# A decoder layer's expert tiles: probabilities by a small DMA, tanh one slot earlier, the last group's tiles overlapped

## Chip, cores and metric
One core of one Trainium2 chip. The metric is the device time of the whole kernel in microseconds (us), median over runs.

## What is computed
One decoder layer over 32 sequences of 128 tokens, width 512, fp32: a selective state-space scan with 64 states, a cross attention with 16 heads, and a mixture of experts, each followed by a layer norm. The change touches the last part, which is, per token row x:

```python
top_val, top_idx = top_k(x @ router_w, 2)               # of 8 experts
probs[t, top_idx] = sigmoid(top_val)
gu = (probs[t, e] * x) @ gate_up_w[e]                    # 512 -> 2*256
h = silu(gate) * up
out = shared(x) + sum_e h @ down_w[e]                    # 256 -> 512
```

## The kernel before
The 32 sequences are worked in 8 groups of 4. A group has a scan and then a stretch of projections, attention, norms and routing. In the scan, for each of 64 states and each of four 128-channel chunks (a slot), ACT makes the decay by an exponential (`dA`, L801) and the scaled input of the next state (`v_tok`, L841), PE turns `v_tok` into PSUM (`turn_v`, L562), DVE runs the recurrence (`hs`, L1136), POOL multiplies by c (`hC`, L1327) and PE adds that to the output in PSUM (`add_y`, L551). The rows of c come by DMA, four states ahead.

For the experts, POOL writes each token's row (512 values of x and 8 halved probabilities, so 520 columns, `ROW`) twice into `xs_dram`, sorted by expert (L1308). They are worked in 15 tiles of 128 rows, each of one expert (`owner_i` tells SP which; `tile_owner` reads it). The tiles of group i-1 are spread over the scan of group i: 5 rounds of 3 tiles, 16 slots (4 states) to a tile. Within a tile (`tile_slot` of each engine, the slot number is s):

- PE: s=1 turns the rows `xg` (L510), s=4 to 7 gate-and-up (L471), s=12 turns h (L479), s=14 and 15 down (L488), all in PSUM bank 7.
- DVE: s=1 copies the turned rows (L1035), s=5 the sum `p_half` (L1038), s=9 the two products of the gate (`glu`, L1018 and L1021), s=15 copies the result to `yo` (L1045).
- ACT: s=11 tanh (L774), which is scaled by `p_half`, s=14 copies the turned h (L779).
- POOL: `pick_p` (L1311 to L1318) multiplies a tile's 8 probability columns by a mask `owner` of the tile's expert; DVE's sum over the 8 then gives the one probability per row.
- SP: the loads of rows, weights (1 MB gate-and-up in three buffers, 512 KB down in one) and the store of the result, between the loads of c, on one queue in program order.

The waits are semaphores with counted values. An engine's instructions run in the written order, so a wait holds whatever is behind it.

The last group's tiles have no scan to lie beside. They run after everything else, by the same `tile_slot` functions with nothing between (L761 to L764, L961 to L964, L1276 to L1279, `tail_tile` L423 on SP, `pick_p` on POOL). Then POOL fetches the rows back (`fetch_rows`), DVE adds and norms them, and the last output is stored. On PE such a tile is rows, gate-and-up, h, down, one after the other in the same bank:

```python
with pe.Fori(0, ROUNDS) as r:
    for q in range(TPR):
        for s in range(16):
            tile_slot(GROUPS - 1, r, q, s)
```

Of the kernel before, what the change touches and what calls it, by code (L numbers as in the profile page):

```python
# [15 lines left out]
P = 128  # L16
B = 32
GB = 4
# [6 lines left out]
E = 8  # L25
# [21 lines left out]
def decoder_layer_kernel(nc, a, out):  # L47
    ctx = ExitStack()
    with ctx:
# [56 lines left out]
        slot = sb("slot", [P, 2 * GB], I32)  # L106
        owner = sb("owner", [P, TILES + 1, E])
        owner_f = sb("owner_f", [P, TILES + 1])
# [3 lines left out]
        first_tile = sb("first_tile", [P, E])  # L112
        p_own = sb("p_own", [P, E])
        p_half = sb("p_half", [P, 1])

# [27 lines left out]
        ao_q = pbc  # L143
        yo = pbc
        x1 = x1p[:, :, 0:D]
        xT = [x2T[:, :, q * P:(q + 1) * P] for q in range(TPR)]
# [73 lines left out]
        d_taken = sem("d_taken")  # L220
        ys_out = sem("ys_out")
        xg_in = [sem(f"xg_in{q}") for q in range(TPR)]
        xt_ready = sem("xt_ready")
        xT_done = sem("xT_done")
        p_picked = sem("p_picked")
        owner_done = sem("owner_done")
        ph_done = sem("ph_done")
        m_done = sem("m_done")
# [55 lines left out]
        def _(sp):  # L284
# [17 lines left out]
            def load_rows(tile, q):  # L302

                sp.dma_start(xg[:, q, :], xs_dram.rearrange("(t p) d -> t p d", p=P)[tile]).then_inc(xg_in[q], 16)

            def tile_owner(tile):

                return sp.value_load(owner_i[0:1, bass.ds(tile, 1)], min_val=1, max_val=E)
# [20 lines left out]
            def head(i, ffn):  # L329

                u0 = (i - 1) * UNITS
                for n in range(HN):
                    next_c(i, n, n, c_dram[n + AHEAD])
                    if ffn and n == 0:
                        sp.wait_ge(xs_out, 16 * 2 * GB * i)
                        load_rows(0, 0)
                    if ffn and n == 0:
                        e = tile_owner(0)
                        sp.wait_ge(acc_done, 3 * i)
                        load_gu(0, e)  # L340

            def round_(i, r, ffn, last):

                u0 = (i - 1) * UNITS + GB
                t0 = (i - 1) * (TILES + 1)
                for j in range(RN):
                    n = HN + r * RN + j
                    q = j // AHEAD
                    tile = r * TPR + q
                    if not (last and j >= RN - AHEAD):  # L350
                        next_c(i, n, j, c_next[r, j])
                    if ffn and j % 4 == 0:
# [70 lines left out]
            def tail_tile(r, q, more):  # L423

                tile = r * TPR + q
                e = tile_owner(tile)
                sp.wait_ge(d_ready, u0 + tile + 1)
                load_down(e)
                if more:
                    load_rows(tile + 1, (q + 1) % TPR)  # L430
                    e = tile_owner(tile + 1)
                    sp.wait_ge(gu_ready, u0 + tile)
                    load_gu((q + 1) % TPR, e)
                sp.wait_ge(d_taken, t0 + tile + 2)
                sp.dma_start(ys_dram.rearrange("(t p) d -> t p d", p=P)[tile], yo[:, :]).then_inc(ys_out, 16)

            with sp.Fori(0, ROUNDS - 1) as r:
                for q in range(TPR):
                    tail_tile(r, q, True)
            for q in range(TPR):  # L440
                tail_tile(ROUNDS - 1, q, q < TPR - 1)
            sp.wait_ge(x_in, 16 * GROUPS)
# [6 lines left out]
        def _(pe):  # L449
# [309 lines left out]
            for s in range(16):  # L759
                shared_slot(GROUPS - 1, s)  # L760
            with pe.Fori(0, ROUNDS) as r:  # L761
                for q in range(TPR):
                    for s in range(16):
                        tile_slot(GROUPS - 1, r, q, s)  # L764


        @block.scalar
        def _(act):
# [7 lines left out]
            def copy_h(u, k_bank):  # L776
# [3 lines left out]
                       ACT.Copy).then_inc(hT_done, 1)  # L780

            def tile_slot(g, r, q, s):
# [176 lines left out]
            for s in range(16):  # L959
                shared_slot(GROUPS - 1, s)  # L960
            with act.Fori(0, ROUNDS) as r:  # L961
                for q in range(TPR):
                    for s in range(16):
                        tile_slot(GROUPS - 1, r, q, s)  # L964


        @block.vector
        def _(dve):
# [61 lines left out]
            def tile_slot(g, r, q, s):  # L1030

                t, u = g * TILES + r * TPR + q, g * UNITS + GB + r * TPR + q
                if s == 1:
                    dve.wait_ge(xt_ready, t + 1)
                    v.tensor_copy(xT[q], bank(7).rearrange("p (k t) -> p k t", k=DC)).then_inc(xT_done, 1)  # L1035
                if s == 5:
                    dve.wait_ge(p_picked, t + 1)
                    v.tensor_reduce(p_half[:, :], p_own[:, :], AX.X, ALU.add).then_inc(ph_done, 1)  # L1038
                if s == 9:
                    dve.wait_ge(ph_done, t + 1)  # L1040
                    glu(u, 7, p_half[:, 0:1])
                if s == 15:
# [24 lines left out]
            def sort_tokens(g):  # L1067
# [26 lines left out]
                tiles = tau[:, :].unsqueeze(2).to_broadcast([P, TILES + 1, E])  # L1094
                v.tensor_tensor(owner[:, :, :], tiles, first_tile[:, :].unsqueeze(1).to_broadcast([P, TILES + 1, E]), ALU.is_ge)
                link(v.tensor_tensor(past, tiles, end_tile[:, :].unsqueeze(1).to_broadcast([P, TILES + 1, E]), ALU.is_ge))
# [162 lines left out]
            v.memset(mx[:, 0, 12:13], 0.0).then_inc(y_added, DC)  # L1259
            v.memset(mx[:, 0, 11:12], 0.0).then_inc(ys_out, 16)  # L1260
            v.memset(xg[:, 0, :], 0.0).then_inc(xg_zero, 1)
            v.memset(v_sb[:, :, :, :], 1.0)
# [11 lines left out]
            for s in range(16):  # L1274
                shared_slot(GROUPS - 1, s)
            with dve.Fori(0, ROUNDS) as r:  # L1276
                for q in range(TPR):
                    for s in range(16):
                        tile_slot(GROUPS - 1, r, q, s)  # L1279
            add_rows(GROUPS - 1)  # L1280
# [4 lines left out]
        def _(pool):  # L1285
# [15 lines left out]
            def scatter_rows(g):  # L1301
# [9 lines left out]
            def pick_p(g, r, q):  # L1311

                pool.wait_ge(xg_in[q], 16 * (g * ROUNDS + r + 1))
                pool.wait_ge(h_done, g * UNITS + GB + r * TPR + q)
                pool.wait_ge(owner_done, g + 1)
                g_.tensor_tensor(p_own[:, :], xg[:, q, D:],  # L1316
                                 owner[:, bass.ds(r * TPR + q, 1), :].rearrange("p a e -> p (a e)"),
                                 ALU.mult).then_inc(p_picked, 1)  # L1318

# [9 lines left out]
            def group(i, ffn, more=True):  # L1329
# [5 lines left out]
                with pool.Fori(0, ROUNDS) as r:  # L1335
                    for j in range(RN):
                        for c in range(DC):
                            if ffn and j % 4 == 1 and c == 0:
                                pick_p(i - 1, r, j // 4)
                            times_c(i, HN + r * RN + j, j, c, 1 + r * TPR + j // 4)  # L1340
# [31 lines left out]
            group(GROUPS - 1, True, more=False)  # L1372
            with pool.Fori(0, ROUNDS) as r:
                for q in range(TPR):
                    pick_p(GROUPS - 1, r, q)
            pool.wait_ge(ys_out, 16 * (TILES * GROUPS + 1))
            fetch_rows(GROUPS - 1)
# [49 lines left out]
```

## Time and profile before

| | before |
|---|---|
| median of 3 runs | 4294.9 us (4286.84 to 4303.95) |
| the profiled execution: own time, span | 4292.6 us, 4290.9 us |
| granted TensorE clock, mean | 0.955 |
| busy over the span | PE 90%, DVE 78%, ACT 72%, POOL 67% |
| HBM traffic over the span | 109 GB/s |
| the last group's tiles | 4087 to 4254 us of the span |

The span runs from the first to the last instruction; what lies around it is 1.7 us here. A busy share is a mean over stages: seven scans with tiles beside them, in which all four engines work, one scan without, eight stretches of projections and attention, and the end. So the shares are read per stretch. PE's times are of matmul records, whose ends are modelled; POOL's are rough. A wait for several semaphores is put down to the one that came last by the profile.

### The profile page before, as it was taken

To read this page: it belongs to the slowest core of one execution; us is meant where nothing else is said; L and a number is where in the kernel's file an instruction comes from. 1 tells how busy PE (TensorE), PEld (TensorE's weight loads), DVE (VectorE), ACT (ScalarE), POOL (GpSimd) and SP (SyncE) were. 2 spreads that over 40 slices of the span, in tenths; PEclk is the share of its full clock that TensorE was granted. 3 is DMA by queue.
4 is the path that set the end of the run, shared out by engine and by line. 5 is a ranking of instruction groups with operands and counts; after the bars stand their busy time and mean duration, and the time that the engine had idled before them with its cause. 6 is when DMAs were issued, how large, how long until landed. Compare 5 with 4: busy or idle time off the path is not lost.

```text
span 4290.9 us, 89597 instructions
## 1 busy us (share of the span) xinstructions
PE 3846.1 (90%) x24432; PEld 2878.7 (67%) x24432; DVE 3328.3 (78%) x4406; ACT 3101.5 (72%) x5450; POOL 2878.3 (67%) x2357
## 2 busy tenths in 40 slices
PE   6888899988999899998999889998899989999764
PEld 4665677755777567765678557776587756876521
DVE  6996589974999569985899749996599867997422
ACT  6995499945998369964899449993599737995300
POOL 4995199942999259971799519993399826996100
PEclk9999899989999899998999989998999989999798
DMA  4112044421444224441344304442144413443053
GB/s 138 53 52 64 14 142 156 149 87 52 145 152 135 65 86 153 152 132 38 117 156 149 116 32 136 152 152 77 56 153 152 130 58 107 148 151 121 23 193 138
DMA packets 181985, 480.58 MB, mean 112 GB/s; under 512 B 23056, under 2 KB 25872, under 8 KB 165264
## 3 DMA queue, kind: packets, MB, share of 16 engines
q1 hardware_dynamic: 169360, 435.86, 31.1%
q0 software_dynamic: 12416, 42.21, 2.9%
q8 instruction: 97, 1.59, 0.1%
q14 instruction: 112, 0.92, 0.1%
HBM read 407.67 MB, written 61.93 MB: 109 GB/s over the span
## 4 chain that ended last, share of the span: by engine, by line
PE 61%; issue 12%; ACT 11%; DVE 9%; POOL 5%; ACTq 0%; POOLq 0%; DVEq 0%; DMA 0%
PE ps L562 14%; PE ps L551 12%; PE ps L454 12%; PE ps L471 9%; PE ps L488 5%; ACT v_tok L841 5%; POOL hC L1327 5%; DVE hs L1136 3%; ACT dA L801 3%; PE ps L708 2%; PE ps L463 1%; PE ps L510 1%; PE ps L698 1%; DVE rs L1193 1%; PE ps L621 1%
## 5 line engine op out<-in xcount | busy, mean ns | idle before, releaser
L1327 POOL TENSOR_TENSOR hC<-hs,c_bc 128x512 f32<-128x512 f32 x2048 | 2548.2, 1306 | 158.1 <-DVE hs L1136 149.6
L1136 DVE TENSOR_TENSOR_SCAN hs<-dA,ps 128x512 f32<-128x512 f32 x2048 | 2357.6, 1203 | 91.4 <-PE ps L562 60.0
L841 ACT ACTIVATE v_tok<-x1T,b_tok 128x512 f32<-128x512 f32 x2048 | 1405.3, 711 | 46.9 <-PE ps L562 31.9
L801 ACT ACTIVATE dA<-dtT,a_neg 128x508 f32<-128x508 f32 x2048 | 1417.1, 709 | 12.0 <-DVE hs L1136 7.3
L562 PE MATMUL ps<-ident,v_tok 128*128 128x128 f32 x8192 | 1248.9, 275 | 84.2 <-DVE hs L1136 66.2
L562 PEld LDWEIGHTS ps<-ident,v_tok 128*128 128x128 f32 x8192 | 971.0, 141 | 503.9 <-issue 253.7
L551 PE MATMUL ps<-ident,hC 128*128 128x128 f32 x8192 | 1246.2, 275 | 47.9 <-POOL hC L1327 14.5
L551 PEld LDWEIGHTS ps<-ident,hC 128*128 128x128 f32 x8192 | 944.2, 140 | 121.4 <-POOL hC L1327 116.1
L471 PE MATMUL ps<-w_gu,x2T 128*128 128x512 f32 x1216 | 632.4, 621 | 12.9 <-DVE x2T L1035 12.1
L1343 POOL TENSOR_TENSOR v_tok<-alibi,negm 128x2048 f32<-128x2048 f32 x32 | 144.4, 4514 | 414.3 <-DVE hs L1190 343.2
L488 PE MATMUL ps<-w_down,hT 128*128 128x512 f32 x608 | 308.8, 601 | 13.2 <-ACT hT L779 13.2
L1306 POOL TENSOR_TENSOR owner<-owner,pbc 128x128 f32<-128x128 f32 x8 | 3.6, 455 | 443.9 <-DVE owner_i L1098 443.9
L471 PEld LDWEIGHTS ps<-w_gu,x2T 128*128 128x128 f32 x1216 | 204.3, 200 | 93.0 <-issue 81.2
L1018 DVE SCALAR_TENSOR_TENSOR pG<-th,ps 128x256 f32<-128x256 f32 x152 | 64.1, 421 | 136.4 <-ACT th L774 69.7
L708 PEld LDWEIGHTS ps<-v_sb,c_bc 128*128 128x128 f32 x1024 | 145.1, 228 | 11.5 <-issue 11.5
L774 ACT ACTIVATE th<-ps,p_half 128x256 f32<-128x256 f32 x120 | 54.5, 455 | 132.6 <-PE ps L471 132.6
L708 PE MATMUL ps<-v_sb,c_bc 128*128 128x33 f32 x1024 | 142.7, 305 | 0.0
L902 ACT ACTIVATE hs<-hs,mx 128x128 f32<-128x128 f32 x256 | 76.5, 387 | 90.6 <-DVE mx L1194 90.6
L1290 POOL TENSOR_TENSOR hC<-x_raw,d_row 128x2048 f32<-128x2048 f32 x8 | 36.1, 4516 | 151.3 <-PE ps L698 140.7
L779 ACT ACTIVATE hT<-ps 128x256 f32<-128x256 f32 x152 | 56.0, 368 | 107.2 <-PE ps L479 107.2
L454 PE MATMUL ps<-w_o,x1T 128*128 128x512 f32 x256 | 120.6, 615 | 12.0 <-ACT x1T L914 12.0
L1316 POOL TENSOR_TENSOR p_own<-xg,owner 128x8 f32<-128x8 f32 x120 | 24.9, 207 | 158.1 <-DVE pG L1021 153.4
(156 smaller groups left out, 3174.6 us busy)
## 6 DMA issues: line engine op xcount, KB each, us to landing
c_bc<-c_dram SPq DMA_DIRECT2D x512, 256.0 KB, 3.4
w_gu<-in_gu SPq DMA_DIRECT2D x128, 1024.0 KB, 6.9
w_down<-in_down SPq DMA_DIRECT2D x128, 512.0 KB, 3.8
xg<-xs_dram SPq DMA_DIRECT2D x120, 260.0 KB, 3.7
ys_dram<-pbc SPq DMA_DIRECT2D x120, 256.0 KB, 3.4
x_raw<-in_x SPq DMA_DIRECT2D x8, 1024.0 KB, 7.2
dA<-in_ctx SPq DMA_DIRECT2D x8, 1024.0 KB, 5.3
uT<-k_one SPq DMA_DIRECT2D x128, 64.0 KB, 2.0
```

The lines of the kernel that those rows point to most:

```text
L454: r = mm(dst, lhs(k), rhs(k), start=(k == 0), stop=(k == n - 1))
L471: r = mm(bank(k_bank), x(k), w_gu[:, buf, k, :], start=(k == 0), stop=(k == DC - 1))
L488: r = mm(bank(k_bank), hT[:, k, :], w_down[:, k, :], start=(k == 0), stop=(k == 1))
L551: r = mm(bank(b)[:, c * P:(c + 1) * P], hC[:, c, b * P:(b + 1) * P], ident[:, :], start=False, stop=False, is_transpose=True, skip_group_c ...
L562: r = nc.tensor.transpose(bank(k_bank)[:, b * P:(b + 1) * P], v_tok[:, j % 2, b, c * P:(c + 1) * P], ident[:, :])
L708: r = mm(bank(6 + c // 2)[:, o:o + DH + 1], pT[:, c, j * P:(j + 1) * P], v_sb[:, b, c, :], start=True, stop=True)
L801: act_fn(dA[:, c, :, 1:P], dtT[:, c, :].rearrange("p (b t) -> p b t", b=GB)[:, :, 1:P], ACT.Exp, scale=a_neg[:, c, bass.ds(n, 1)]).then_in ...
L841: act_fn(v_tok[:, slot, b, :], u_tok[:, b, :], ACT.Copy, scale=b_tok[:, b, bass.ds(n, 1)]).then_inc(v_act, 1)
L902: act_fn(probs[b % 2][:, j, c, :], probs[b % 2][:, j, c, :], ACT.Exp, bias=mx[:, b % 2, r:r + 1]).then_inc(s_exp, 1)
L1136: v.tensor_tensor_scan(hs[:, c, :], dA[:, c, :, :].rearrange("p b t -> p (b t)"), bank(4 + (DC * j + c) % 3), 0.0, ALU.mult, ALU.add).then ...
L1327: g_.tensor_tensor(hC[:, c, :], hs[:, c, :], c_bc[:, j % AHEAD, :], ALU.mult).then_inc(hc_done, 1)
L1343: g_.tensor_tensor(bias, alibi[:, :, :, :], negm[:, b, :].unsqueeze(1).unsqueeze(1).to_broadcast([P, HPG, KV, P]), ALU.add).then_inc(bias_ ...
```

## The change
A tile's probability is read from `xs_dram` directly: SP, which knows the tile's expert e, loads the one column `D + e - 1` of the tile's 128 rows, 4 bytes each, into a column of `p_half` (three buffers, three semaphores `p_in`). The product on POOL, the sum on DVE, and the mask `owner` with its making in the sorting are gone; POOL does a 128x1 product instead of the mask's. DVE's products and ACT's tanh wait for `p_in`. ACT's tanh is in slot 10 instead of 11.

For the last group each engine has its own sequence. Gate-and-up goes to banks 1 to 3, h to bank 4, down to banks 5 to 7, the turned rows to bank 0. The down weights have three buffers (two in `hs`), the results three (two in `hC`). Within a tile's step PE works gate-and-up of the next tile and turns the rows of the one after; ACT instead of DVE copies the turned rows. All the rest stays.

```diff
-        owner = sb("owner", [P, TILES + 1, E])
+        turn_on = sb("turn_on", [P, 1])
...
-        p_own = sb("p_own", [P, E])
-        p_half = sb("p_half", [P, 1])
+        p_half = sb("p_half", [P, TPR])
...
+        down_of = [hs[:, 0:2, :], hs[:, 2:4, :], w_down[:, :, :]]
+        yo_of = [pbc[:, :], hC[:, 0, :], hC[:, 1, :]]
...
+            def load_p(tile, q, e):
+
+                rows = xs_dram.rearrange("(t p) d -> t p d", p=P)[tile]
+                sp.dma_start(p_half[:, q:q + 1], rows[:, bass.ds(e + (D - 1), 1)],
+                             allow_slow_non_contiguous=True).then_inc(p_in[q], 16)
...
                         load_gu((q + 1) % TPR, e)
+                        load_p(tile + 1, (q + 1) % TPR, e)
...
-            load_rows(0, 0)
+            for q in range(TPR):
+                load_rows(q, q)
             e = tile_owner(0)
             load_gu(0, e)
...
+            load_p(0, 0, e)
+            last_down(0, e)
+            e = tile_owner(1)
+            last_down(1, e)
+            load_p(1, 1, e)
+            sp.wait_ge(gu_ready, u0)
+            load_gu(1, e)
+            e = tile_owner(2)
+            load_gu(2, e)
+            load_p(2, 2, e)
+            sp.wait_ge(d_ready, u0 + 1)
+            last_down(2, e)
+
+            def last_tile(r, q, more):
...
+                if more:
+                    e = tile_owner(tile + TPR)
+                    sp.wait_ge(gu_ready, u0 + tile + 1)
+                    load_gu(q, e)
+                    sp.wait_ge(d_ready, u0 + tile + 2)
+                    last_down(q, e)
+                    load_rows(tile + TPR, q)
+                    load_p(tile + TPR, q, e)
                 sp.wait_ge(d_taken, t0 + tile + 2)
-                sp.dma_start(ys_dram.rearrange("(t p) d -> t p d", p=P)[tile], yo[:, :]).then_inc(ys_out, 16)
+                sp.dma_start(ys_dram.rearrange("(t p) d -> t p d", p=P)[tile], yo_of[q]).then_inc(last_ys_out[q], 16)
...
+            def last_step(r, q, ahead):
+
+                u = G * UNITS + GB + r * TPR + q
+                if ahead >= 1:
+                    last_gu(r + (q + 1) // TPR, (q + 1) % TPR)
+                turn_h(u, H_BANK)
+                if ahead >= 2:
+                    last_x(r + (q + 2) // TPR, (q + 2) % TPR)
+                pe.wait_ge(last_down_in[q], 16 * (r + 1))
+                pe.wait_ge(d_taken, G * (TILES + 1) + r * TPR + q - 1)
+                pe.wait_ge(hT_done, u + 1)
+                for k in range(2):
+                    m = mm(bank(D_BANK + q), hT[:, k, :], down_of[q][:, k, :], start=(k == 0), stop=(k == 1))
+                m.then_inc(d_ready, 1)
...
-                if s == 11:
-                    act.wait_ge(ph_done, t + 1)
-                    tanh(u, 7, p_half[:, 0:1])
+                if s == 10:
+                    act.wait_ge(p_in[q], 16 * (g * ROUNDS + r + 1))
+                    tanh(u, 7, p_half[:, q:q + 1])
...
+                tanh(u, 1 + q, p_half[:, q:q + 1])
+                copy_h(u, 4)
+                if more:
+                    copy_x(t + 2, (q + 2) % TPR, 0)
...
-                if s == 5:
-                    dve.wait_ge(p_picked, t + 1)
-                    v.tensor_reduce(p_half[:, :], p_own[:, :], AX.X, ALU.add).then_inc(ph_done, 1)
...
+                glu(u, 1 + q, p_half[:, q:q + 1])
+                dve.wait_ge(last_ys_out[q], 16 * (r + 1))
+                dve.wait_ge(d_ready, u + 2)
+                v.tensor_copy(yo_of[q], bank(5 + q)).then_inc(d_taken, 1)
...
-                g_.tensor_tensor(owner[:, :, :], owner[:, :, :], past, ALU.subtract).then_inc(owner_done, 1)
+                g_.tensor_tensor(turn_on[:, :], ones[:, 0:1], ones[:, 0:1], ALU.mult)
```

The order on ACT around the tanh in a scan (`dA` the exponential, `v_tok` the scaling, `th` the tanh), before:

```order
L801 ACTIVATE dA<-dtT,a_neg 128x4x127 [waits scan_done]
L841 ACTIVATE v_tok<-x1T,b_tok 128x512
L786 ISA
L772 REGISTER_ALU [waits ph_done]
L774 ACTIVATE th<-ps,p_half 128x256 [waits s_done,gu_ready]
```

The same place now:

```order
L854 ISA
L836 REGISTER_ALU [waits p_in0]
L838 ACTIVATE th<-ps,p_half 128x256 [waits s_done,gu_ready]
L869 ACTIVATE dA<-dtT,a_neg 128x4x127 [waits scan_done]
L909 ACTIVATE v_tok<-x1T,b_tok 128x512
```

The tanh stands ahead of slot 11's exponential and scaling instead of behind them.

The order on PE in the last group's tiles (`xg` is rows turned, `w_gu` gate-and-up, `pG` h turned, `w_down` or `hs` down), one tile before:

```order
L510 MATMUL ps<-ident,xg 128x128 [waits d_taken,xg_in1]
L510 MATMUL ps<-ident,xg 128x128 x3
L516 REGISTER_ALU
L517 ISA [waits xT_done]
L471 MATMUL ps<-w_gu,x2T 128x512 [waits gu_in1]
L471 MATMUL ps<-w_gu,x2T 128x512 x3
L477 REGISTER_ALU
L479 MATMUL ps<-ident,pG 128x128 [waits h_done]
L479 MATMUL ps<-ident,pG 128x128
L523 ISA
L488 MATMUL ps<-w_down,hT 128x512 [waits hT_done,down_in]
L488 MATMUL ps<-w_down,hT 128x512
```

One step now:

```order
L498 MATMUL ps<-w_gu,x2T 128x512 [waits gu_in2,xT_done]
L498 MATMUL ps<-w_gu,x2T 128x512 x3
L504 REGISTER_ALU
L506 MATMUL ps<-ident,pG 128x128 [waits h_done]
L506 MATMUL ps<-ident,pG 128x128
L794 ISA
L795 ISA [waits xg_in0]
L797 MATMUL ps<-ident,xg 128x128 [waits xT_done]
L797 MATMUL ps<-ident,xg 128x128 x3
L815 REGISTER_ALU [waits last_down_in1]
L818 MATMUL ps<-hs,hT 128x512 [waits hT_done,d_taken]
L818 MATMUL ps<-hs,hT 128x512
```

Gate-and-up is that of the next tile, the turned rows are those of the tile after it, h and down are of the tile itself.

## Rows read from the trace of the kernel before

**Rows 1.** Busy time by engine, clock and DMA in three stretches (columns in the first line).
```profile
core 0: us, PE busy (x) PEld busy (x) DVE busy (x) ACT busy (x) POOL busy (x), PEclk, DMA share, GB/s
3600.00:3900.00 300.00, 291.17 (x2107) 239.03 (x2106) 289.30 (x303) 295.24 (x491) 288.81 (x246) 1.00 0.46 148
4099.00:4105.00 6.00, 5.39 (x8) 2.03 (x8) 0.17 (x2) 0.29 (x1) 0.00 (x0) 0.72 0.85 306
4111.00:4122.00 11.00, 6.91 (x20) 2.74 (x18) 2.56 (x6) 0.86 (x2) 0.20 (x1) 1.00 0.51 191
```
**Rows 2.** Chain of waits, one tile of the last scan: start us, us, what.
```profile
3850.83 0.66 PE ps L562 x4
...
3864.76 0.45 PE ps L562 x4
...
3865.24 1.32 ACT v_tok L841 x2
```
**Rows 3.** Timeline of the same tile: start, length, engine, what, [idle before].
```profile
3865.47 1.02 PE L471 MATMUL ps<-w_gu,x2T 128*128 128x512 f32 x2
...
3866.97 2.33 DVE L1136 TENSOR_TENSOR_SCAN hs<-dA,ps 128x512 f32<-128x512 f32 x2 [0.49 <-PE ps L562]
...
3867.70 0.71 ACT L801 ACTIVATE dA<-dtT,a_neg 128x508 f32<-128x508 f32 x1
...
3868.31 0.70 ACT L841 ACTIVATE v_tok<-x1T,b_tok 128x512 f32<-128x512 f32 x1
...
3868.93 0.45 ACT L774 ACTIVATE th<-ps,p_half 128x256 f32<-128x256 f32 x1
...
3869.41 0.42 DVE L1018 SCALAR_TENSOR_TENSOR pG<-th,ps 128x256 f32<-128x256 f32 x1
...
3869.83 0.60 PE L562 MATMUL ps<-ident,v_tok 128*128 128x128 f32 x4
...
3870.26 2.32 DVE L1136 TENSOR_TENSOR_SCAN hs<-dA,ps 128x512 f32<-128x512 f32 x2
```
**Rows 4.** Waits of DVE, 3600 to 3900: us in total, times, longest.
```profile
DVE pG L1018 <- issue: 2.2, 9, 0.3
DVE pG L1018 <- ACT th L774: 0.8, 4, 0.2
```
**Rows 5.** Groups by line, 3601 to 3891, of DVE, ACT and POOL.
```profile
L1038 DVE TENSOR_REDUCE p_half<-p_own 128x1 f32<-128x8 f32 x14 | 1.9, 135 | 0.0
...
L841 ACT ACTIVATE v_tok<-x1T,b_tok 128x512 f32<-128x512 f32 x223 | 153.2, 711 | 4.2 <-PE ps L562 4.2
...
L1316 POOL TENSOR_TENSOR p_own<-xg,owner 128x8 f32<-128x8 f32 x14 | 2.9, 207 | 0.0
```
**Rows 6.** Timeline, the last group's tiles.
```profile
4080.64 0.33 SPq L304 DMA_DIRECT2D xg<-xs_dram  x1
...
4088.61 3.70 PE L471 MATMUL ps<-w_gu,x2T 128*128 128x512 f32 x8 [0.78 <-DVE x2T L1035]
...
4117.28 0.44 PE L479 MATMUL ps<-ident,pG 128*128 128x128 f32 x2 [1.64 <-DVE pG L1021]
...
4118.29 1.95 PE L488 MATMUL ps<-w_down,hT 128*128 128x512 f32 x4 [0.57 <-ACT hT L779]
...
4120.35 0.69 DVE L1045 COPY pbc<-ps 128x512 f32<-128x512 f32 x1 [3.12 <-PE ps L488]
...
4253.44 0.69 DVE L1045 COPY pbc<-ps 128x512 f32<-128x512 f32 x1 [3.12 <-PE ps L488]
```
**Rows 7.** DMA, 4087 to 4253: queue's packets, MB, share of 16 engines; landing.
```profile
q1 hardware_dynamic: 8209, 29.95, 49.5%
...
w_gu<-in_gu SPq DMA_DIRECT2D x14, 1024.0 KB, 5.6
```
**Rows 8.** DMA, 12 to 32: the first loads.
```profile
DMA packets 3170, 4.47 MB, mean 223 GB/s; under 512 B 1209, under 2 KB 1468, under 8 KB 3042
...
q1 hardware_dynamic: 3170, 4.47, 63.6%
```

More of the change, by code:

```diff
@@ L221, in decoder_layer_kernel @@
         ys_out = sem("ys_out")
+        last_down_in = [sem(f"last_down_in{q}") for q in range(TPR)]
+        last_ys_out = [sem(f"last_ys_out{q}") for q in range(TPR)]
         xg_in = [sem(f"xg_in{q}") for q in range(TPR)]
@@ L224, in decoder_layer_kernel @@
         xT_done = sem("xT_done")
-        p_picked = sem("p_picked")
-        owner_done = sem("owner_done")
-        ph_done = sem("ph_done")
+        p_in = [sem(f"p_in{q}") for q in range(TPR)]
         m_done = sem("m_done")
@@ L418, in _, with last_down @@
             sp.wait_ge(acc_done, 3 * GROUPS)
-            load_rows(0, 0)
+            def last_down(q, e):
+                sp.dma_start(down_of[q], a["down"][e]).then_inc(last_down_in[q], 16)
+            for q in range(TPR):
+                load_rows(q, q)
             e = tile_owner(0)
             load_gu(0, e)
-            def tail_tile(r, q, more):
+            load_p(0, 0, e)
+            last_down(0, e)
[10 more added lines that the diff above has]
+            def last_tile(r, q, more):
                 tile = r * TPR + q
-                e = tile_owner(tile)
-                sp.wait_ge(d_ready, u0 + tile + 1)
-                load_down(e)
                 if more:
[L430 to L433, printed above, removed]
+                    e = tile_owner(tile + TPR)
[5 more added lines that the diff above has]
+                    load_p(tile + TPR, q, e)
                 sp.wait_ge(d_taken, t0 + tile + 2)
-                sp.dma_start(ys_dram.rearrange("(t p) d -> t p d", p=P)[tile], yo[:, :]).then_inc(ys_out, 16)
+                sp.dma_start(ys_dram.rearrange("(t p) d -> t p d", p=P)[tile], yo_of[q]).then_inc(last_ys_out[q], 16)
             with sp.Fori(0, ROUNDS - 1) as r:
                 for q in range(TPR):
-                    tail_tile(r, q, True)
+                    last_tile(r, q, True)
             for q in range(TPR):
-                tail_tile(ROUNDS - 1, q, q < TPR - 1)
+                last_tile(ROUNDS - 1, q, False)
             sp.wait_ge(x_in, 16 * GROUPS)
@@ L760, in _, with last_x, last_gu @@
                 shared_slot(GROUPS - 1, s)
-            with pe.Fori(0, ROUNDS) as r:
+            G = GROUPS - 1
+            X_BANK, GU_BANK, H_BANK, D_BANK = 0, 1, 4, 5
+            def last_x(r, q):
+                pe.wait_ge(xg_in[q], 16 * (G * ROUNDS + r + 1))
+                pe.wait_ge(xT_done, G * TILES + r * TPR + q)
+                for c in range(DC):
+                    tr = nc.tensor.transpose(bank(X_BANK)[:, c * P:(c + 1) * P], xg[:, q, c * P:(c + 1) * P], ident[:, :])
+                tr.then_inc(xt_ready, 1)
+            def last_gu(r, q):
+                pe.wait_ge(xT_done, G * TILES + r * TPR + q + 1)
+                pe.wait_ge(gu_in[q], 16 * (G * (ROUNDS + 1) + r + 2 if q == 1 else G * ROUNDS + r + 1))
+                gu_terms(GU_BANK + q, lambda k: xT[q][:, k, :], q, 0, DC)
+            def last_step(r, q, ahead):
[11 more added lines that the diff above has]
+                m.then_inc(d_ready, 1)
+            last_x(0, 0)
+            last_x(0, 1)
+            last_gu(0, 0)
+            with pe.Fori(0, ROUNDS - 1) as r:
                 for q in range(TPR):
-                    for s in range(16):
-                        tile_slot(GROUPS - 1, r, q, s)
+                    last_step(r, q, 2)
+            for q in range(TPR):
+                last_step(ROUNDS - 1, q, TPR - 1 - q)
         @block.scalar
@@ L780, in copy_h, with copy_x @@
                        ACT.Copy).then_inc(hT_done, 1)
+            def copy_x(t, q, k_bank):
+                act.wait_ge(xt_ready, t + 1)
+                act_fn(xT[q], bank(k_bank).rearrange("p (k t) -> p k t", k=DC), ACT.Copy).then_inc(xT_done, 1)
             def tile_slot(g, r, q, s):
                 t, u = g * TILES + r * TPR + q, g * UNITS + GB + r * TPR + q
-                if s == 11:
-                    act.wait_ge(ph_done, t + 1)
-                    tanh(u, 7, p_half[:, 0:1])
+                if s == 10:
+                    act.wait_ge(p_in[q], 16 * (g * ROUNDS + r + 1))
+                    tanh(u, 7, p_half[:, q:q + 1])
                 if s == 14:
@@ L960, in _, with last_step @@
                 shared_slot(GROUPS - 1, s)
-            with act.Fori(0, ROUNDS) as r:
+            G = GROUPS - 1
+            def last_step(r, q, more):
+                t = G * TILES + r * TPR + q
+                u = G * UNITS + GB + r * TPR + q
+                act.wait_ge(p_in[q], 16 * (G * ROUNDS + r + 1))
+                tanh(u, 1 + q, p_half[:, q:q + 1])
+                copy_h(u, 4)
+                if more:
+                    copy_x(t + 2, (q + 2) % TPR, 0)
+            copy_x(G * TILES, 0, 0)
+            copy_x(G * TILES + 1, 1, 0)
+            with act.Fori(0, ROUNDS - 1) as r:
                 for q in range(TPR):
-                    for s in range(16):
-                        tile_slot(GROUPS - 1, r, q, s)
+                    last_step(r, q, True)
+            for q in range(TPR):
+                last_step(ROUNDS - 1, q, q == 0)
         @block.vector
@@ L1035, in tile_slot @@
                     v.tensor_copy(xT[q], bank(7).rearrange("p (k t) -> p k t", k=DC)).then_inc(xT_done, 1)
-                if s == 5:
-                    dve.wait_ge(p_picked, t + 1)
-                    v.tensor_reduce(p_half[:, :], p_own[:, :], AX.X, ALU.add).then_inc(ph_done, 1)
                 if s == 9:
-                    dve.wait_ge(ph_done, t + 1)
-                    glu(u, 7, p_half[:, 0:1])
+                    dve.wait_ge(p_in[q], 16 * (g * ROUNDS + r + 1))
+                    glu(u, 7, p_half[:, q:q + 1])
                 if s == 15:
@@ L1094, in sort_tokens @@
                 tiles = tau[:, :].unsqueeze(2).to_broadcast([P, TILES + 1, E])
-                v.tensor_tensor(owner[:, :, :], tiles, first_tile[:, :].unsqueeze(1).to_broadcast([P, TILES + 1, E]), ALU.is_ge)
                 link(v.tensor_tensor(past, tiles, end_tile[:, :].unsqueeze(1).to_broadcast([P, TILES + 1, E]), ALU.is_ge))
@@ L1260, in _ @@
             v.memset(mx[:, 0, 11:12], 0.0).then_inc(ys_out, 16)
+            for q in range(TPR):
+                v.memset(mx[:, 1, 4 + q:5 + q], 0.0).then_inc(last_ys_out[q], 16)
             v.memset(xg[:, 0, :], 0.0).then_inc(xg_zero, 1)
@@ L1275, in _, with last_step @@
                 shared_slot(GROUPS - 1, s)
+            G = GROUPS - 1
+            def last_step(r, q):
+                t = G * TILES + r * TPR + q
+                u = G * UNITS + GB + r * TPR + q
+                dve.wait_ge(p_in[q], 16 * (G * ROUNDS + r + 1))
+                glu(u, 1 + q, p_half[:, q:q + 1])
+                dve.wait_ge(last_ys_out[q], 16 * (r + 1))
+                dve.wait_ge(d_ready, u + 2)
+                v.tensor_copy(yo_of[q], bank(5 + q)).then_inc(d_taken, 1)
             with dve.Fori(0, ROUNDS) as r:
                 for q in range(TPR):
-                    for s in range(16):
-                        tile_slot(GROUPS - 1, r, q, s)
+                    last_step(r, q)
             add_rows(GROUPS - 1)
@@ L1309, in scatter_rows @@
                                           x1p[:, m % GB, :], None).then_inc(xs_out, 16)
[L1311 to L1318, printed above, removed]
             def times_c(i, n, j, c, n_block):
@@ L1337, in group @@
                         for c in range(DC):
-                            if ffn and j % 4 == 1 and c == 0:
-                                pick_p(i - 1, r, j // 4)
                             times_c(i, HN + r * RN + j, j, c, 1 + r * TPR + j // 4)
@@ L1372, in _ @@
             group(GROUPS - 1, True, more=False)
[L1373 to L1376, printed above, removed]
+            for q in range(TPR):
+                pool.wait_ge(last_ys_out[q], 16 * (ROUNDS + 1))
             fetch_rows(GROUPS - 1)
```

## Prediction, made before the changed kernel ran

> **What bounds the kernel now.** I read the stretches first. In the scans of groups 1 to 7 every engine is full: of 300 us PE is busy 291.2, DVE 289.3, ACT 295.2, POOL 288.8, at a granted clock of 1.00 [rows 1]. In the last group's tiles at the end PE is busy 6.9 of 11 us and the others hardly at all, with DMA at half its share [rows 1]: a serial chain. So a tile in a scan can gain only what stands on the chain between full engines, and a tile at the end whatever can be overlapped. There are 105 of the first (7 x 15) and 15 of the second.
>
> A tile in a scan takes 20.7 us. The chain of waits shows PE without a break from 3850.83 to 3865.21 [rows 2]. What follows is read from the timeline, since the chain goes over to ACT there, which is ahead of need: PE goes on until about 3866.9, when DVE, idle for 0.49, gets its data; then two scans (2.33), the gate's two products after the tanh, and the next scan at 3870.26 [rows 3], which frees PE 1.2 us later for the next round of the same pattern. Of DVE's part 0.11 us is waiting: scans end at 3869.30, the tanh runs from 3868.93 to 3869.38, the product starts at 3869.41 [rows 3]. Over 14 to 15 tiles DVE waits 2.2 + 0.8 = 3.0 us before this product, 13 times [rows 4], so 0.21 us a tile. DVE's sum takes 0.135 and POOL's product 0.207 [rows 5]; the sum lies in slot 5, where PE has the chain and DVE is about to wait 0.49 for it anyway.
>
> **Part 1, the scans.** Removed per tile: 0.135 us of DVE and 0.207 us of POOL, both under the cover of PE's 16 us; 0 on the path. The sum would count only if DVE no longer waited those 0.49 us for PE. POOL waits on DVE, not the reverse.
> Moved: tanh goes one slot forward, ahead of one exponential and one scaling, so 1.2 us earlier (the two stand 3867.70 and 3868.31 in front of it [rows 3]). It would start at 3867.70, and its input is there: the last gate-and-up pair starts at 3865.47 and lasts 1.02 [rows 3], 1.2 us of margin. The 0.21 us wait before DVE's product goes: 105 x 0.21 = 22 us. I take 21, since one of the fourteen tiles read has no such wait.
> What is late next: the exponential and the scaling behind the tanh come some 0.4 later. The scaling (of batch 3) then ends at about 3869.4, and PE turns it as the last of the four transposes that begin at 3869.83, 0.2 earlier in the new pattern: some 0.5 us of slack are left of 0.8. Then ACT is the limit: its idle time is 4.2 us in 14 tiles [rows 5], 0.30 a tile. So this part gives 0 (some other wait takes its place) to 105 x 0.30 = 31 us, and the wait itself, 21, is the nearest row to what is removed.
> Added: one small DMA a tile on SP's queue and a wait on it in ACT and DVE. It is issued behind the expert weights of the next tile, a whole tile (20 us) before it is read, and a 1 MB transfer lands in 5.6 us [rows 7]. SP itself mostly stands waiting for POOL there, and the four-deep loads of c behind it are needed some 15 us later. Cost 0 in the scans; if the cover of 20 us were gone it would be a landing of some 2 to 6 us per tile, which nothing here suggests.
> The comparison (DVE) and product (POOL) dropped from the sorting come once a group and lie beside PE's matmuls of the shared expert: 0. So does POOL's new 128x1 product: 0.
>
> **Part 2, the last group.** Now the first gate-and-up matmul starts at 4088.61 and the last copy of results ends at 4253.44 + 0.69 = 4254.1; from the third tile's copy at 4120.35 to the fifteenth's it is 133.1 us for 12 tiles, 11.1 each [rows 6]. In the new order PE does, per tile, in this order: gate-and-up of the next tile, turning h, turning rows of the one after, down. Gate-and-up (eight matmul records) takes 3.70 us and down (four) 1.95 with the end of the last one [rows 6]; the next can be issued some 0.2 before that, so 3.5 and 1.75. A piece of four transposes takes 0.45 [rows 2]. Between turning h and down there are 4118.29 - 4117.28 = 1.0 us for ACT's copy [rows 6]; the 0.45 of the row transposes lies inside. Sum 3.5 + 1.0 + 1.75 = 6.25 us a tile.
> What is hidden, and how well: after down of the previous tile DVE has its copy (0.69) and two products (0.42 [rows 3] and about 0.5), some 2.1 us with the hand-overs, under 3.5 us of gate-and-up. ACT's copy of x comes right behind its copy of hT and is done before down is. Weights: the load for three tiles ahead is issued about 2 us into a step, lands 5.6 us later when the queue is free, and is needed after 12. SP stands behind each copy of results before it issues the next weights; this costs nothing at these margins.
> DMA: 29.95 MB took 49.5% of 16 engines over 166 us for 14 tiles [rows 7], so 5.87 us of all engines per tile, 364 GB/s at full share. Plus the small transfer: 128 pieces of 4 bytes, 8 per engine. Nothing like it is in the trace. Lower bound 0. Upper bound: each costs as much as a mean packet, 0.495 x 166 x 16 / 8209 = 0.160 us, so 1.28 us a tile. The nearest row is the start, where 1209 of 3170 packets are under 512 B: 63.6% of 20 us x 16 is 203.5 us of engine time, of which 4.47 MB at 364/16 GB/s are 196, leaving 7.5 us, under 0.01 us a piece [rows 8]. I take 0.02, so 0.16 a tile and 6.03 for DMA. That is so close below PE's 6.25 that I add 0.15: **6.4 us a tile**, bounds 6.25 and 5.87 + 1.28 = 7.15.
> The Trainium skill speaks against this transfer: "DMA: Bandwidth & Descriptors", section "Bandwidth", gives a floor of about 10.5 ns per packet for small ones, and its section "Rules for kernel authors" says that a strided last dimension becomes one descriptor per element; as an estimate by that page 128 x 10.5 ns = 1.34 us a tile, and a tail bound by DMA at 7.2 us a tile.
> Clock: four of the fifteen tiles now run gate-and-up at a lower clock (one of them 0.72 in 4099 to 4105, 5.39 us of PE for what took 3.70) [rows 1, 6]. With PE busy over nine tenths of the time, as in the scans at 1.00 [rows 1], I expect none of it; if it went on, 4 x 1.7 = 7 us.
> Start: three loads of rows instead of one stand before the weights. Up to the second tile's gate-and-up weights 3852 KB (3.94 MB) must land: 10.8 us at 364 GB/s from 4080.64, and 2.7 of latency (5.6 less 2.9 for 1 MB [rows 6, 7]), so 4094. From there 13 steps to the start of the last gate-and-up: 4094 + 13 x 6.4 = 4177.2. Behind it 6.25 (that matmul, turn, down of the fourteenth tile), 1.05 for its copy, 1.0 for the products, 1.0 turn to down, 2.05 down, 0.7 copy: 12.0, end at 4189.2. **Gain 4254.1 - 4189.2 = 65 us.** The fetch of rows and the last norm behind it are unchanged.
>
> **Sum.** Against the profiled execution's own 4292.6: 21 + 65 = 86, so 4206.6. The median of the runs shown is 2.3 above it: **4209 us**, about 2.0% faster.
>
> **Rivals.**
> (a) The scans gain nothing: ACT at 98.4% busy, or PE, takes up the 0.21 us. For it: four engines over 96%. Against it: PE's idle time (8.8 us) and ACT's are larger than the wait. 4209 + 21 = 4230.
> (b) The tail is bound by DMA because the 4-byte pieces are dear: 13 x (7.15 - 6.4) = 10 us more, 4219. For it: 5.87 us of 6.25 are used before. Against it: the start's small packets cost next to nothing. The Trainium skill's packet floor (same page and section) gives the same to within a microsecond.
> (c) The tiles do not overlap as written: SP's single queue, which waits for the copy of results before it issues weights, spaces them to some 9 us. 4209 + 13 x 2.6 = 4243. Against it: three buffers of everything and 12 us of lead.
> (d) Slower: ACT reaches the tanh in slot 10 before gate-and-up is done (PE's slot 7) and stands, and with it every exponential. The margin is 1.2 us in the tile read. Each microsecond of stall costs 105 us, so the 65 of the tail are eaten at 0.62 us a tile, that is when ACT runs 1.8 us further ahead of PE than now; at 1.0 us: 4295 - 65 + 105 = 4335. Against it: ACT cannot run further ahead, it already waits for PE two slots earlier (0.29 at slot 9).
>
> **Chances.** Forecast 0.60; (a) 0.18; (b) 0.12; (c) 0.06; (d) 0.04, of which 0.03 is slower by over 0.5% and 0.01 within it; 0.5% (21 us) is about what a measurement of this kernel can tell from no change. Faster 0.95 (a small part of (c) fails further: 0.01 to no change), same 0.02, slower 0.03. Range: low 4191 is the forecast with ACT's whole idle time gained (10 more), 6.25 a tile (2) and 5 for the scatter of runs (4287 to 4304 before); high 4242 is (a) and (b) together, 4240, with a little of the scatter. It leaves out (c) in part, (d) and tails.
>
> **What would show it.** In the profile after: tiles at the end 6.3 to 6.6 us apart and the last copy about 65 us earlier; granted clock 1.00 there; DMA share over nine tenths in that stretch. In the scans: no wait before DVE's first product, a tile in 20.5 instead of 20.7. Wrong if the wait for PE before DVE's scans grows by what the product's wait loses (a), if PE waits for weights in the tail with DMA at its full share (b) or not at it (c), or if ACT waits for PE's gate-and-up (d).

## The result, and the profile after

| | before | changed |
|---|---|---|
| median | 4292.9 us (4 runs, 4286.8 to 4304.0) | 4223.6 us (4 runs, 4222.3 to 4225.5) |
| ratio | | 0.9836, interval 0.9815 to 0.9857 |
| profiled execution: own time, span | 4292.6, 4290.9 | 4222.3, 4220.6 |

The change is 1.6% faster. The forecast was 4209, its range 4191 to 4242: the direction and both places of the gain were right, and each gain was smaller than forecast (9 us instead of 21 in the scans, 55 instead of 65 at the end).

Where the 70.3 us of span went, from the starts of DVE's scans and of the stores in both traces: the first scan starts 2.3 us earlier (first loads), the seven scans with tiles are 9.0 us shorter in sum (a scan 332.8 to 331.4), the stretches between them 2.6, and everything behind the last scan 56.4.

**The scans.** The waits of DVE in the changed kernel, 3600 to 3900 (us in total, times, longest), stand beside [rows 4]:

```profile
DVE hs L1215 <- POOL hC L1410: 5.6, 11, 0.5
DVE hs L1215 <- PE ps L589: 4.6, 16, 0.5
```

No wait before the product (now L1101) is left, as forecast; there were 3.0 us of it. But 5.6 us of waiting for POOL are new, where DVE waited for PE alone before (6.7). The timeline of a tile's slots 8 to 9, to be read beside [rows 3]:

```profile
3851.74 1.34 ACT L909 ACTIVATE v_tok<-x1T,b_tok 128x512 f32<-128x512 f32 x2 [0.35 <-PE ps L589]
3851.74 1.22 DVE L1215 TENSOR_TENSOR_SCAN hs<-dA,ps 128x512 f32<-128x512 f32 x1 [0.21 <-PE ps L589]
...
3853.47 2.33 DVE L1215 TENSOR_TENSOR_SCAN hs<-dA,ps 128x512 f32<-128x512 f32 x2 [0.51 <-POOL hC L1410]
...
3854.20 0.45 ACT L838 ACTIVATE th<-ps,p_half 128x256 f32<-128x256 f32 x1
...
3855.72 0.40 DVE L1101 SCALAR_TENSOR_TENSOR pG<-th,ps 128x256 f32<-128x256 f32 x1
```

The tanh is done 1.07 us before its product starts. The 0.49 us in which DVE stood for PE ahead of its two scans are now 0.51 for POOL. By the starts of the second product, a tile takes 20.75 us where it took 20.86, 20.86 and 20.80 in turn (20.84 on average).

**The last group.** The chain of waits (start us, us, what), one step and the start of the next:

```profile
4085.46 0.33 SPq L431
4085.98 3.50 DMA xg<-xs_dram
...
4089.60 0.65 PE ps L797 x4
4090.26 1.73 PE ps L818 x4
4092.14 0.33 SPq L431
4092.66 3.99 DMA xg<-xs_dram
```

Between the second gate-and-up and the last it does not run over gate-and-up (L498) at all. It goes: down of a tile done (L818), SP issues the down weights (L431) and then the rows, the rows land 3.5 to 5.0 us later, PE turns them (L797), down of the next tile. From the gate-and-up at 4085.13 (the second step) to the last one at 4170.76 it is 85.6 us for 12 steps, so 7.14 a step on average (single ones 6.6 to 8.2) instead of 11.1 [rows 6], with 6.4 forecast. The average is that of one trace: the kernel with tanh back in slot 11 (below) has the same last group, and there the same 12 steps take 90.9 us, 7.6 each, with 15.6 us of waiting for the rows. The waits of PE in 4066 to 4184 name it in one row:

```profile
PE ps L797 <- DMA xg<-xs_dram: 13.3, 12, 2.2
```

The stretch in the middle, with the columns of [rows 1]:

```profile
4100.00:4130.00 30.00, 26.01 (x78) 12.24 (x77) 6.67 (x14) 5.39 (x12) 0.00 (x0) 1.00 0.85 299
```

The DMA engines are at 0.85, not over 0.9 as forecast, and 13% of PE's time is free at full clock. From the first gate-and-up (4073.76) to the end of the last copy (4183.55 + 0.70) it is 110.5 us, where it was 165.5.

### The profile page after: what moved, and what is told of

Read it like the earlier page. It is cut to its first block, busy times and chain, and to the rows that moved or that the text cites. A ratio compares the mean times of both kernels' runs of the same rounds, so it can differ in the third digit from the quotient of the medians.

```text
span 4220.6 us, 89191 instructions
## 1 busy us (share of the span) xinstructions
PE 3846.3 (91%) x24432; PEld 2877.4 (68%) x24432; DVE 3303.6 (78%) x4266; ACT 3092.0 (73%) x5465; POOL 2860.2 (68%) x2237
## 2 busy tenths in 40 slices
DMA packets 199266, 480.66 MB, mean 114 GB/s; under 512 B 40336, under 2 KB 43152, under 8 KB 182544
## 4 chain that ended last, share of the span: by engine, by line
PE 60%; issue 12%; DVE 10%; ACT 8%; POOL 6%; DMA 2%; DVEq 1%; POOLq 0%; ACTq 0%; SPq 0%
PE ps L589 13%; PE ps L481 12%; PE ps L578 12%; PE ps L498 9%; POOL hC L1410 5%; PE ps L515 5%; DVE hs L1215 4%; ACT v_tok L909 3%; PE ps L735 2%; ACT dA L869 1%; PE ps L725 1%; DMA xg<-xs_dram 1%; PE ps L490 1%; PE ps L537 1%; DVE pG L1101 1%
## 5 line engine op out<-in xcount | busy, mean ns | idle before, releaser
L498 PE MATMUL ps<-w_gu,x2T 128*128 128x512 f32 x1216 | 620.2, 610 | 1.8 <-DMA w_gu<-in_gu 1.0
L515 PE MATMUL ps<-w_down,hT 128*128 128x512 f32 x548 | 286.3, 612 | 7.6 <-ACT hT L843 4.7
L498 PEld LDWEIGHTS ps<-w_gu,x2T 128*128 128x128 f32 x1216 | 201.9, 197 | 81.7 <-issue 78.3
L481 PE MATMUL ps<-w_o,x1T 128*128 128x512 f32 x256 | 122.9, 624 | 11.1 <-ACT x1T L982 11.1
L1285 DVE TENSOR_TENSOR x1p<-ps,x1p 128x512 f32<-128x512 f32 x32 | 22.1, 690 | 134.5 <-PE ps L481 134.5
L1390 POOL DMA_INDIRECT x2T<-ys_dram,slot x32 | 30.7, 961 | 132.6 <-DMA ys_dram<-hC 124.2
L481 PE MATMUL ps<-w_out,dtT 128*128 128x512 f32 x256 | 113.9, 603 | 7.2 <-DVE dtT L1247 7.2
```

Of the source, the lines that this page charges most:

```text
L481: r = mm(dst, lhs(k), rhs(k), start=(k == 0), stop=(k == n - 1))
L498: r = mm(bank(k_bank), x(k), w_gu[:, buf, k, :], start=(k == 0), stop=(k == DC - 1))
L515: r = mm(bank(k_bank), hT[:, k, :], w_down[:, k, :], start=(k == 0), stop=(k == 1))
```

## Experiments

**Rows loaded early.** On top of the change, SP issues the rows of three tiles ahead before the weights instead of behind the wait for down. Their buffer is free then, since the wait for gate-and-up of that tile is behind the turning of its rows.

```diff
                     sp.wait_ge(gu_ready, u0 + tile + 1)
+                    load_rows(tile + TPR, q)
                     load_gu(q, e)
                     sp.wait_ge(d_ready, u0 + tile + 2)
                     last_down(q, e)
-                    load_rows(tile + TPR, q)
```

> The last group's tiles stand 7.15 us apart (4085.13 to 4170.92 for 12 steps), and PE waits 0.65 to 2.2 us before it turns the rows of the tile two ahead. Here the load of those rows is issued ahead of the weights, as soon as the gate-and-up of their buffer's tile is done, some 4 us earlier. Theory R (the landing of the rows sets the step): the wait goes, the step falls to PE's 6.3 us (6.2 to 6.5), 12 x 0.8 = 10 us less than the changed kernel, about 4214. Theory D (the DMA engines are the limit, at a share of 0.82 with a burst each step): the wait moves to the weights or the down weights, the step stays over 7.0, the time within 2 us of 4223.6.

Measured: 4208.3 us (4205.1 to 4216.1, 5 runs), ratio to before 0.9794 (0.9774 to 0.9815). One step of its last group in the timeline, and 70 us of it:

```profile
4090.51 0.38 PE L506 MATMUL ps<-ident,pG 128*128 128x128 f32 x2
4090.73 0.60 PE L797 MATMUL ps<-ident,xg 128*128 128x128 f32 x4
...
4091.46 1.95 PE L818 MATMUL ps<-w_down,hT 128*128 128x512 f32 x4
...
4093.25 3.60 PE L498 MATMUL ps<-w_gu,x2T 128*128 128x512 f32 x8
...
4096.68 0.38 PE L506 MATMUL ps<-ident,pG 128*128 128x128 f32 x2
```

```profile
4077.00:4147.00 70.00, 68.46 (x208) 33.07 (x207) 16.50 (x33) 15.28 (x35) 0.00 (x0) 1.00 0.94 332
```

The rows are turned right behind h (4090.73), and from h to h it is 6.17 us, the same in every step after the second. Theory R holds and D falls: with DMA at 0.94 PE, busy 68.46 of 70 us, still sets the step. The gain is 12 x 0.97 = 11.6 us by the steps; the medians differ by 15, within their scatter of some 8.

**Tanh back in slot 11**, on the changed kernel.

```diff
-                if s == 10:
+                if s == 11:
                     act.wait_ge(p_in[q], 16 * (g * ROUNDS + r + 1))
```

> The changed kernel with tanh back in slot 11. A tile in a scan took 20.86, 20.86, 20.80 us before and takes 20.75 after, a scan 332.8 and 331.4 us. Theory T (the earlier tanh gives the gain of the scans, POOL takes over as the next limit): tiles back at 20.84 on average, scans at 332.8, 7 x 1.4 = 10 us slower than the changed kernel. Theory S (the sum and the product that were removed give it): tiles stay at 20.75, scans at 331.4, no difference.

**Tanh in slot 10 alone**, on the kernel before.

```diff
-                if s == 11:
+                if s == 10:
                     act.wait_ge(ph_done, t + 1)
```

> The kernel before with tanh in slot 10 and nothing else. Theory T: tiles at 20.75, scans at 331.4 us, 10 us faster than before, about 4283. Theory S: tiles stay at 20.80 to 20.86, scans at 332.8, the same time as before (4293). If both the tanh and the removed work are needed, something between, with a wait of DVE for the sum or for POOL.

Measured: with tanh back in slot 11 the tiles take 20.86, 20.86, 20.80 again and most scans 332.8 (332.5 to 333.2), and DVE's waits before the product are back (2.3 + 0.8 us in 3600 to 3900, 2.2 + 0.8 before); the median is 4228.7 (4225.7 to 4234.5), 5 us over the changed kernel. The scans account for 10; its stretches between scans were 8 us shorter in the trace than the changed kernel's, which no edit touches.

```profile
DVE hs L1215 <- PE ps L589: 8.0, 16, 0.5
DVE pG L1101 <- issue: 2.3, 9, 0.3
DVE pG L1101 <- ACT th L838: 0.8, 4, 0.2
```

With tanh in slot 10 alone, sum and product still there, the tiles take 20.75 and the scans 331.4, with a median of 4284.3 (9 runs) against 4293.4 (19 runs), ratio 0.9965 (0.9949 to 0.9981). Its one row of DVE's waits:

```profile
DVE hs L1136 <- PE ps L562: 7.2, 14, 0.5
```

So theory T holds for its first half: the whole gain of the scans is the tanh's, and the product and the sum give none of it. Its second half falls: here DVE never waits for POOL, and the tile is 20.75 all the same. The wait for POOL in the changed kernel is not the limit. DVE's waits and its sum are 7.2 + 0.135 x 14 = 9.1 us here, and its waits alone 5.6 + 4.6 = 10.2 in the changed kernel; that the wait for POOL stands where the sum's time was is likely from this, but not shown, since the kernel with tanh in slot 11 has no sum either and waits for PE alone.

**The last group serial**, on the changed kernel: the tiles one after the other by `tile_slot` as before, with the small transfer in them (`load_p` behind `load_gu` in `tail_tile`).

```diff
-            with sp.Fori(0, ROUNDS - 1) as r:
-                for q in range(TPR):
-                    last_tile(r, q, True)
+            with sp.Fori(0, ROUNDS - 1) as r:
+                for q in range(TPR):
+                    tail_tile(r, q, True)
```

> The changed kernel with the last group's tiles one after the other as before, the small transfer kept in them. By the traces the pipeline is worth 55 us (span 70.3 less, of which 15.2 were gained by the last scan's end): 4223.6 + 55 = 4279, tiles 11.0 apart. If the small transfer costs something in a serial tile it is seen here as more than 11.1 a tile; rival: the pipeline is worth the 65 forecast and the scans lost something that I misread, 4289.

Measured: 4280.7 us (9 runs), ratio to before 0.9966 (0.9952 to 0.9979). The overlap is worth 57 us (4280.7 - 4223.6). What is left, 12.7, is the scans' 9 and scatter. Tiles stand 10.5 to 12.4 us apart with one of 14.0, where the kernel before had 10.5 to 12.5. The one of 14.0 lies where the granted clock was 0.72 (4180 to 4186, down in 3.51 us instead of 1.96), and tanh in slot 10 alone, which has no small transfer, shows three of about 14. So the small transfer costs a serial tile nothing that shows.

**Which engine holds the tile at 20.75 us.** Four kernels with the early rows, one engine relieved in each. All leave work out, as their expectations say.

```diff
+                    act_fn(th[:, 0:8], bank(7)[:, 0:8], ACT.Tanh, scale=p_half[:, q:q + 1]).then_inc(th_done, 1)
```

> What holds a tile in a scan at 20.75 us once DVE's wait for the tanh is gone? Four kernels, each with the early rows of the experiment before and with one engine relieved; read from the tiles' distance, not the time. Here ACT's tanh of a tile works 8 columns instead of 256 (its output is wrong), 0.2 to 0.3 us less ACT a tile. If ACT is the limit (it was 98.4% busy before): 20.5. If not: 20.75, as I now expect, since ACT waits 0.35 us for PE in each tile.

```diff
-                    v.tensor_copy(yo[:, :], bank(7)).then_inc(d_taken, 1)
+                    v.tensor_copy(yo[:, 0:8], bank(7)[:, 0:8]).then_inc(d_taken, 1)
```

> The copy of a tile's result in the scans works 8 columns instead of 512, leaving the rest out: 0.6 us less DVE a tile. If DVE's own work is the limit: 20.75 - 0.6 = 20.15 (or 20.4, where ACT comes next). If DVE stands on the chain only between PE's stretches, and this copy (slot 15) lies in PE's stretch: 20.75.

```diff
-                elif 4 <= s < 8:
+                elif 4 <= s < 8 and s != 5:
                     tile_gu(g, r, q, s - 4, s - 3)
```

> One of the four gate-and-up terms of a tile in the scans is left out: 0.86 us less PE a tile. If PE's unbroken stretch of 16 us is the chain: 20.75 - 0.86 = 19.9, cut short by the next limit, ACT or POOL at 20.2 to 20.4. If PE is not the limit: 20.75.

```diff
+                w = 64 if n_block is not 0 and j % 4 == 2 and c == 3 else TG
+                g_.tensor_tensor(hC[:, c, 0:w], hs[:, c, 0:w], c_bc[:, j % AHEAD, 0:w], ALU.mult).then_inc(hc_done, 1)
```

> One of POOL's sixteen products of a tile works 64 columns instead of 512 (the rest left out): about 1.0 us less POOL a tile. If POOL is the limit that took the tanh's place (DVE now waits 0.51 us for it in slot 9): 20.3 to 20.5. If it only passes on PE's lateness: 20.75.

| relieved (slot) | by, us a tile | tile | scan |
|---|---|---|---|
| nothing (rows early) | | 20.75 | 331.4 to 331.8 |
| ACT (10) | 0.2 (tanh 0.25 instead of 0.45) | 20.55 | 328.6 |
| DVE (15) | 0.5 (copy 0.14 instead of 0.67) | 20.75 | 331.8 |
| PE (5) | 0.86 | 20.20 | 323.0 |
| POOL (11) | 1.0 (product 0.32 instead of 1.28) | 20.75 | 331.6 |

PE and ACT hold the tile together: ACT gives its saving in full and PE 0.55 of 0.86. DVE's work in slot 15 and POOL's in slot 11 hold nothing, though DVE's waits name POOL. They were relieved in one slot each, so this does not say that their work is free everywhere: DVE's wait in slot 9 did count, 0.09 of its 0.21. I had expected 20.75 for ACT; that was wrong.

**Where ACT's work counts.** Is it the delay of the scaled input that PE needs in slot 12, or ACT's work wherever it stands? Both kernels on top of the early rows:

```diff
+                        if ffn and DC * (j % 4) + c == 11:
+                            scale_u(i, HN + r * RN + j + 1, (j + 1) % 2, 3)
+                            tile_slot(i - 1, r, j // 4, 10)
+                            exps(i, HN + r * RN + j, c)
+                            continue
```

> With the early rows; in ACT's slot 11 the order is now scaling of batch 3, tanh, exponential, where it was tanh (end of slot 10), exponential, scaling. Leaving most of the tanh out gave 20.55 for 20.75, leaving out DVE or POOL work nothing, so ACT's lateness reaches PE by the scaled input. Theory L (PE's turn at slot 12 waits for the scaling of batch 3, which the tanh and the exponential delay): the scaling is 1.0 us earlier and the tile falls to 20.55 to 20.65, 10 to 20 us less in all. Theory W (ACT's whole work is the limit, wherever the tanh stands): 20.75, no change. If DVE's product waits again because the tanh is 0.6 us later: above 20.75.

> As b1, with the scaling of batch 2 ahead too: in ACT's slots 10 and 11 the order is both scalings, tanh, both exponentials. Theory L: the same as b1 or up to 0.05 us a tile better. Theory W: 20.75. If the exponential of slot 10 comes too late for DVE: a new wait of DVE for ACT's exponential and above 20.75.

Measured: both 20.75 us a tile and scans of 331.4 to 331.8; medians 4213.6 (4211.1 to 4217.6) and 4210.9 (4207.7 to 4220.3), not told apart from the early rows' 4208.3. Theory L falls. Within slots 10 and 11 it makes no difference what stands first, as long as DVE's product need not wait.

**The price of the 4-byte pieces.** Early rows, and three more such transfers for each tile from the fourth on:

```diff
+                    for m in range(3):
+                        rows = xs_dram.rearrange("(t p) d -> t p d", p=P)[tile + TPR]
+                        sp.dma_start(spare[:, bass.ds(3 * (tile + TPR) + m, 1)], rows[:, bass.ds(e + (D - 1), 1)],
+                                     allow_slow_non_contiguous=True).then_inc(spare_in, 16)
```

> The kernel with the early rows, and three more transfers of the same 128 pieces of 4 bytes for each of the last group's tiles from the fourth on, into a spare tile: 24 pieces more per DMA engine and tile. The step is 6.17 us there, with the DMA engines at a share of 0.88 over 85 us, so 5.4 us a tile and 0.75 to spare. If a piece costs what I took (0.02 us): 0.48 more, the share rises to about 0.95 and the step stays at 6.17. If it costs as much as a mean packet (0.160 us): 3.8 us more and steps of 9.3. SP has 3 more issues of 0.35 us a step, which the step has room for.

Measured: steps of 6.17 us, and over 70 us of it:

```profile
4090.00:4160.00 70.00, 68.58 (x208) 33.16 (x206) 16.49 (x33) 15.17 (x34) 0.00 (x0) 1.00 0.93 321
```

The share is 0.93, where the like stretch without them had 0.94. At my 0.02 us it would have risen by 0.48/6.17 = 0.08. So a piece costs under 0.01 us of its engine, as the start's packets had it [rows 8]; in the trace the record of a 4-byte packet lasts 0.009 us. The 0.160 of a mean packet is out by more than ten times. The transfers are not without effect: SP's three issues take 1.43 us, and the down weights land 6.5 us after their issue instead of 4.6, which the step has room for. The run's one time (4217.9) is over the early rows' 4208.3, but its trace shows no step longer: the last scan ends 11.7 us later, before any of the added transfers.

## Why the prediction was right, and where not

- **Where the time is**: right. 56 of 70 us came from the last group, 9 from the scans.
- **The sum and the product at nothing**: right, shown by the tanh moved alone.
- **The tanh, 105 x 0.21 = 21 us**: the mechanism was right (the wait is gone and comes back with slot 11), the term was mis-sized: 9 us. The wait's whole length was taken as gain, with ACT's idle 0.30 a tile as the next bound. But that idle time is not spare: the relief runs show that PE's work and ACT's both count while each still waits. Of 0.21 freed, 0.09 arrived. The kernel before had a sign of it in the piece of the chain that the prediction set aside as "ahead of need":

```profile
3868.41 0.61 ACT v_tok L841
3869.02 0.36 ACT th L774
3869.38 0.62 ACT dA L801
...
3870.26 1.22 DVE hs L1136
```

The chain goes from PE over ACT's scaling, tanh and exponential to DVE's scan. So the tanh is on it as work of ACT, and in slot 10 it can be still: the changed kernel's chain has 0.37 us of it at 3833.63, and POOL's product instead in the tile after. Taking half of that work out gave 0.20 a tile; moving it took away only DVE's wait. Why 0.09 of the 0.21 arrived, and not more or less, is not shown.
- **Rival (a)**, PE or ACT takes up the 0.21 us: more than half came true, 12 of the 21 us. DVE's wait before its scans grew from 6.7 to 10.2 us in 3600 to 3900 (the sum that fell away can account for 1.9 of it), which was its sign, and a tile takes 20.75 and not 20.5.
- **The step of the last group, 6.4 us**: measured 7.14. PE's part was right to 0.08 (6.25 worked out, 6.17 once nothing else binds). The 0.15 added for DMA was not needed. What failed is the sentence that SP's waits cost nothing at these margins. It had been worked out for the weights, 12 us of lead, and was taken over for all buffers. The rows of three tiles ahead stand behind the wait for down on SP's queue, and PE turns them in the next step but before its down. The issue is at 4085.98, PE has h turned and wants them at 4088.95, and they land after 3.5 us or more (median 3.9). There are three buffers, but only 3.0 us of lead.
- **Rival (b)**, DMA as the bound: refuted twice. At 0.94 of the DMA engines PE still sets the step, and the pieces cost their engines nearly nothing. That the measured step, 7.14, is the upper bound of 7.15 that the prediction had for dear pieces is chance. The estimate of 1.34 us a tile from the page of the Trainium skill ("DMA: Bandwidth & Descriptors", section "Bandwidth") is not borne out: three more transfers would be 4.0 us a step by it, and the step did not move. The Trainium skill's 10.5 ns per packet (same section) is near the 9 ns that a 4-byte packet's record lasts here; the estimate took all 128 packets one behind the other, where the prediction's own count has 8 on each of 16 engines. The Trainium skill's rule of one descriptor per element (same page, "Rules for kernel authors") agrees with the trace: packets under 512 B went from 23056 to 40336, which is 120 transfers of 128 pieces and 16 more each.
- **Rival (c)**, SP's queue spaces the tiles: this was the mechanism, but through the rows behind the wait for down, not the weights behind the copy of results, and with 0.7 us a step over the 6.4 and not 2.6.
- **Rival (d)**: ACT never waited for gate-and-up in a scan.
- **Clock**: at 1.00 in the steady part as forecast, but lower at both ends. It was 0.54 in 4074 to 4077.7, with PE busy 2.19 of the 4 us before, and the first two gate-and-ups took 8.80 us together. It was 0.61 in 4179 to 4183, with PE busy 2.74 of the 5 us before, and the last down took 3.65 instead of 1.95. That makes the end, from the start of the last gate-and-up, 13.5 us instead of 12.0.

65 - 55 and 21 - 9 make 22 us too much; some 6 came back in the first loads and the stretches outside the scans and tiles, which scatter by as much from run to run. So the time lies inside the range because the range had room for both shortfalls, and in part by luck: both terms of the sum were too large, and these 6 us had no term.

## What to carry to other kernels

In a pipeline over tiles ask of every buffer, and not of the heaviest transfer alone, how long it is from the instruction that the issuing queue waits for to the first use; the number of buffers says nothing when the load stands behind a later wait in program order. When engines are all over 95% busy, a wait of 0.2 us taken away is worth some fraction of it: which engines hold the step is shown by relieving each a little, not by the names in the waits. The best version measured is the change with the rows' load ahead of the weights, 4208.3 us.

## What was not expected of the hardware

- The 16 DMA engines held a share of 0.94 at 332 GB/s for 70 us with transfers of 256 KB to 1 MB and the 4-byte pieces among them, and the landing of the 1 MB transfer was 6.0 us (median) in that stretch, against 5.6 in the half-idle one before [rows 7].
- Runs with the same scans and last steps differ by up to 13 us in the stretches between scans (sums of 1212 to 1225 us with the early rows, the relieved and the reordered kernels), which is larger than most effects here. Distances between like instructions in the trace repeat to 0.02 us and decided the experiments where medians could not.

Open: what exactly closes the loop between PE and ACT in a scan's tile. That ACT's work counts wherever it stands in slots 10 and 11 is shown; the slot in which PE takes it over is not.
